# AdaLN block with attention and experts on one core: one maximum and one exponential instruction for two heads

## The chip, the cores and the metric

The kernel runs on one core of a Trainium2 chip. The metric is the time of one execution on the device in microseconds (us). The engines are TensorE (PE in the profile; its weight loads are PEld), VectorE (DVE), ScalarE (ACT), GpSimd (POOL) and SyncE (SP), which issues most of the transfers. Each runs its own list of instructions in order, and they wait for each other by semaphores. Matmul results go to PSUM, which has eight banks of 128 partitions x 512 fp32 values here.

## What is computed

A block of a transformer with eight sequences ("batches") of 256 tokens, width 256: a modulated layer norm, attention with 16 heads of 16 dimensions, a residual, a second modulated norm and a routed feed-forward part (14 experts, top 2, and a shared one). The change lies in the attention:

```python
q = Q.reshape(B, S, 16, 16).transpose(0, 2, 1, 3)      # k and v alike; B = 8, S = 256
scores = einsum('bhqd,bhkd->bhqk', q, k) / sqrt(16)
attn = softmax(scores, axis=-1)
out = einsum('bhqk,bhkd->bhqd', attn, v)
```

The softmax subtracts each row's maximum before the exponential; everything is fp32 in accuracy.

## The kernel before

The program has three stages: preparations and the first batches' projections, attention over eight batches, then routing and the experts. Only attention is touched.

**Two passes over the scores.** q and k are split into a high and a low part, stacked with partition rows 0 to 49 for the even heads and 64 to 113 for the odd ones (`qst`, `kst`, four stacks used in turn). For each head, TensorE makes the scores twice. The first pass has queries on the partitions, 128 x (2 x 256), in a bank `SM[e]` with e = head % 2 (`max_half`, L500). VectorE takes each query's maximum from it (`max_unit`, L1052) into `mx`. After a whole batch, the maxima are transposed (`turn_maxima`, L512), negated and split by ScalarE and VectorE (`keep_m_hi`, `keep_m_lo`), and a transfer places them as two more rows in the query stack (`place_maxima`). The second pass, with keys on the partitions, so gives scores less their maximum in a bank `ST[e]` (`score_half`, L522). ScalarE takes the exponential of the 128 x 512 values (`exponential`, L864) into `probs`. `weigh` (L536) multiplies four heads' exponentials with the values, in 16 small matmuls.

**What a bank waits for.** `ST` and `SM` have two banks each, one for even and one for odd heads. TensorE fills one while the other is read: the scores of head n wait for `exp_done` of head n - 2 (`after(pe, exp_done, b*HEADS+h-1)`), and the maxima of head m for `max_done` of head m - 2.

**The order.** The order is written out by hand. All engines run the same loop over the batches b and heads h. The maxima run ahead of the scores: `maxima_at(step)` gives the heads whose maxima belong to a step. From step 5 on that is head step + LEAD, with LEAD = 23. In the first five steps there are two heads a step, since 18 (FIRST) are done before the loop. TensorE works in pairs of heads (h even): it interleaves one matmul of the maxima with one of the scores, for the first head and then for the second. Since LEAD is odd, a matmul of the maxima lies on the other group of rows than the scores beside it, except in the first steps. Behind each pair comes other work, called the filler of its step below. VectorE and ScalarE go head by head.

The steps are called P0, P2, ..., P14 by the h of their pair. Fillers on TensorE:

| step | filler |
|---|---|
| P0 | `turn_tokens` of batch b+3 (4 transposes), `weigh(b-1, 3)` |
| P2 | `project_k` of b+3 |
| P4 | `turn_output` of b-1 |
| P6 | `weigh(b, 0)` |
| P8 | `turn_back` of b-1, `project_v` of b+2 |
| P10 | `turn_maxima` of b+1, `weigh(b, 1)` |
| P12 | `project_out` of b-1, `weigh(b, 2)` |
| P14 | `project_q` of b+3 |

In batch 0, P4, P6 and P8 have the modulation rows (`modulation_rows`, L450) in place of some of these, and P12 has only its weighing. From batch 5 on `turn_tokens`, `project_k` and `project_q` are over, from batch 6 on `project_v` too. The maxima end at step P8 of batch 6. From P12 of batch 6 on, the second norm's transposes (`turn_second`) and the router are put between the heads.

VectorE has its own fillers between maxima: parts of the split (`keep_q_lo` at h = 0, `keep_k_lo` at h = 7), `statistics2` at h = 3, `weighed_by_sum` at h = 5 and 6, `keep_v` at 10, `keep_m_lo` at 11, `statistics` at 12, `keep_attention` at 14, and in batch 0 `modulation_rows` (nine small operations, L1015 to L1022) at h = 12, ahead of `statistics`.

SyncE's transfers into the stacks wait for the splits; the pair P0 of a batch also waits for `mrow_in`, the transfer that places the maxima.

## Time and profile before

| | |
|---|---|
| median of 3 runs | 461.47 us (459.38 to 463.6) |
| the profiled execution | 461.21 us |
| its span in the trace | 459.3 us |
| TensorE busy | 397.9 us, 87% of the span |
| VectorE busy | 270.2 us, 59% |
| ScalarE busy | 169.6 us, 37% |
| 128 maxima on VectorE (L1052) | 85.0 us |
| 128 exponentials on ScalarE (L864) | 72.1 us |
| attention's scores (L522), first and last start | 49.7 and 227.4 us |

The busy time is a share of the whole span, over stages with different limits. Which engine bounds attention is seen where waits end last, and in the chain of work that ended last: the trace is followed back from the last instruction, at each step to what released it. In the timeline a row is a start, a duration, the engine, the line, what is written from what, and in brackets how long the engine stood before and for whom; rows of one line that follow each other are merged (x4 is four). Matmuls overlap each other, so a start of the next instruction says more than an end.

### The profile page before, as it was taken

The numbers are of one execution on the slowest core, as the hardware profiler recorded it, in microseconds if no ns is written. First come the engines' busy times: TensorE is split into PE (matmuls) and PEld (weight loads), VectorE is DVE, ScalarE is ACT, GpSimd is POOL, SyncE is SP. The second block draws the span as 40 slices with busy tenths as digits, with TensorE's granted clock in tenths as the row PEclk, the third lists the DMA queues.
The fourth block names the chain that finished last, engine by engine and source line by source line (L and its number), as shares of the span: only waits on it lengthen the run. The fifth ranks groups of instructions, "written<-read, shape, count | busy, mean of one in ns | idle before, by whom it ended". The sixth has DMA issues, their size and how long they took to land.

```text
span 459.3 us, 7233 instructions
## 1 busy us (share of the span) xinstructions
PE 397.9 (87%) x2357; PEld 273.3 (60%) x2357; DVE 270.2 (59%) x587; ACT 169.6 (37%) x357; POOL 200.2 (44%) x217
## 2 busy tenths in 40 slices
PE   7969797999999999899887999989999999999300
PEld 7836443666666656566454476576777777776300
DVE  6566647487786868735436639614555655444593
ACT  2210434557575666545322522312222222321330
POOL 4120004207292525441005372257777777774272
PEclk9785789799999999999879999989999999999855
DMA  7496703354342704118008407213333333341772
GB/s 252 100 174 189 135 3 92 89 117 117 71 138 51 180 24 101 49 13 282 1 0 302 185 23 151 48 55 95 103 103 97 102 103 105 97 111 59 254 234 72
DMA packets 37816, 51.41 MB, mean 112 GB/s; under 512 B 4942, under 2 KB 32846, under 8 KB 37526
## 3 DMA queue, kind: packets, MB, share of 16 engines
q1 hardware_dynamic: 32502, 38.37, 32.1%
q0 software_dynamic: 4320, 11.80, 8.5%
q10 hardware_dynamic: 960, 0.79, 0.6%
q8 instruction: 21, 0.34, 0.3%
q14 instruction: 13, 0.11, 0.1%
HBM read 27.97 MB, written 10.13 MB: 83 GB/s over the span
## 4 chain that ended last, share of the span: by engine, by line
PE 74%; DVE 15%; issue 3%; DMA 3%; SPq 2%; ACT 1%; POOL 0%; DVEq 0%; POOLq 0%; ACTq 0%
PE bank L781 11%; PE bank L705 9%; PE bank L796 9%; PE bank L500 8%; PE bank L463 7%; PE bank L536 5%; DVE mx L1052 5%; PE bank L719 4%; PE bank L564 4%; PE bank L488 3%; DVE wgu L1351 3%; PE bank L789 2%; PE bank L522 2%; PE bank L771 2%; PE bank L587 2%
## 5 line engine op out<-in xcount | busy, mean ns | idle before, releaser
L1052 DVE TENSOR_REDUCE mx<-bank 128x2 f32<-128x512 f32 x128 | 85.0, 684 | 47.4 <-PE bank L500 46.2
L864 ACT ACTIVATE probs<-bank 128x512 f32<-128x512 f32 x128 | 72.1, 597 | 56.0 <-PE bank L522 55.8
L500 PE MATMUL bank<-kst,qst 48*128 48x256 f32 x256 | 58.9, 342 | 15.9 <-DVE mx L1052 12.4
L500 PEld LDWEIGHTS bank<-kst,qst 48*128 48x128 f32 x256 | 38.2, 201 | 44.4 <-DVE mx L1052 22.7
L781 PE MATMUL bank<-wgu,hbT 128*128 x180 | 60.9, 461 | 0.6 <-ACT hbT L950 0.6
L1475 POOL DMA_INDIRECT chosen<-ob,dest x45 | 44.9, 998 | 19.5 <-issue 10.7
L522 PE MATMUL bank<-qst,kst 50*128 50x256 f32 x256 | 51.8, 321 | 0.9 <-ACT probs L864 0.9
L1465 POOL DMA_INDIRECT gathered<-h_rows,tok x45 | 44.6, 992 | 16.6 <-issue 14.8
L1307 DVE TENSOR_TENSOR hg<-bsil,bank 128x176 f32<-128x176 f32 x45 | 15.2, 338 | 55.4 <-ACT bsil L959 46.4
L796 PE MATMUL bank<-wd,hgT 96*128 x180 | 46.4, 379 | 0.6 <-DVE hgT L1327 0.6
L796 PEld LDWEIGHTS bank<-wd,hgT 96*128 96x128 f32 x180 | 33.9, 189 | 12.7 <-issue 3.8
L536 PE MATMUL bank<-probs,vst 128*32 128x256 f32 x512 | 36.6, 401 | 1.2 <-ACT probs L864 1.2
L781 PEld LDWEIGHTS bank<-wgu,hbT 128*128 128x128 f32 x180 | 30.7, 190 | 10.4 <-issue 0.8
L522 PEld LDWEIGHTS bank<-qst,kst 50*128 50x128 f32 x256 | 33.8, 188 | 3.5 <-ACT probs L864 1.8
L959 ACT ACTIVATE bsil<-bank 128x176 f32<-128x176 f32 x45 | 14.3, 317 | 48.4 <-PE bank L781 48.4
L1394 POOL TENSOR_TENSOR att<-att,mod 128x512 f32<-128x512 f32 x6 | 7.6, 1269 | 56.0 <-DVE att L1091 56.0
L950 ACT ACTIVATE hbT<-bank 128x256 f32<-128x256 f32 x45 | 17.2, 384 | 33.0 <-PE bank L771 33.0
L312 POOL TENSOR_TENSOR sgT<-sgT,sup 128x512 f32<-128x512 f32 (+1 forms) x12 | 15.4, 1279 | 30.8 <-ACT sup L920 29.6
L719 PE MATMUL bank<-sd,sgT 128*128 128x256 f32 (+1 forms) x96 | 23.3, 402 | 0.5 <-DVE ob L1337 0.5
L1337 DVE COPY ob<-bank 128x256 f32<-128x256 f32 x45 | 19.0, 423 | 7.0 <-PE bank L796 7.0
L705 PE MATMUL bank<-h2Ta,sgu 128*128 128x512 f32 (+1 forms) x48 | 22.6, 621 | 0.0
L536 PEld LDWEIGHTS bank<-probs,vst 128*32 128x32 f32 x512 | 13.9, 112 | 13.9 <-issue 5.9
(184 smaller groups left out, 669.2 us busy)
## 6 DMA issues: line engine op xcount, KB each, us to landing
wgu<-in_wgu SPq DMA_DIRECT2D x2, 2464.0 KB
wgu<-chosen SPq DMA_DIRECT2D x8, 512.0 KB, 7.6
qst<-qk_hi SPq DMA_DIRECT2D x28, 128.0 KB, 3.1
kst<-qk_hi SPq DMA_DIRECT2D x28, 128.0 KB, 4.0
mod<-mod_scr SPq DMA_DIRECT2D x8, 384.0 KB, 3.9
wd<-in_wd SPq DMA_DIRECT2D x2, 1232.0 KB
h_rows<-h SPq DMA_DIRECT2D x8, 256.0 KB, 5.6
out<-x SPq DMA_DIRECT2D x8, 256.0 KB, 2.2
```

Of the source, the lines that this page charges most:

```text
L463: mm = pe.matmul(out[:, c * SEQ:(c + 1) * SEQ], w[:, k, c * P:c * P + P], hT[b % 2][:, k, :], start=(k == 0), stop=(k == KC - 1))
L500: mm = pe.matmul(SM[e][:, qt * SEQ:(qt + 1) * SEQ], qst[b % STACKS][rows, pair, qt * P:qt * P + P], kst[b % STACKS][rows, pair, :], start= ...
L522: mm = pe.matmul(ST[e][:, kt * SEQ:(kt + 1) * SEQ], kst[b % STACKS][rows, pair, kt * P:kt * P + P], qst[b % STACKS][rows, pair, :], start= ...
L536: mm = pe.matmul(PV[32 * j:32 * j + 32, (g % 2) * SEQ:(g % 2 + 1) * SEQ], vst[b % 3][:, kt, 4 * g + j, :], probs[:, (g % 2) * 4 + j, kt, : ...
L705: mm = pe.matmul(GATE_UP[j % 2][side][0:rows, :], sgu[:, k, at:at + rows], h2T(k, slice(c * CHUNK, (c + 1) * CHUNK)), start=(k == 0), stop ...
L719: mm = pe.matmul(DOWN[half][:, t * HID:(t + 1) * HID], sgT[c % 2][0:rows, m, tok:tok + P], sd[0:rows, m, :], start=(m == 0), stop=(m == 2))
L781: mm = pe.matmul(GU[u][:, 0:2 * INTER], hbT[u][:, k, :], wgu[:, k, ds(e, 1), :].rearrange("p o n -> p (o n)"), start=(k == 0), stop=(k == ...
L796: mm = pe.matmul(OUT[u][:, 0:HID], hgT[u][:, s, :], wd[:, s, ds(e, 1), :].rearrange("p o n -> p (o n)"), start=(s == 0), stop=(s == 1))
L864: act.activation(probs[:, (g % 2) * 4 + j], ST[h % 2][:], ACT.Exp).then_inc(exp_done, 1)
L1052: dve.tensor_reduce(mx[b % 2][:, :, at], SM[e][:].rearrange("p (t k) -> p t k", t=TPB), AX.X, ALU.max).then_inc(max_done, 1)
L1465: pool.indirect_dma_start(hb[n % GATHERS], None, h2_rows, bass.IndirectOffsetOnAxis(ap=tok[:, n:n + 1], axis=0)).then_inc(hb_in[n % GATHER ...
L1475: pool.indirect_dma_start(chosen, bass.IndirectOffsetOnAxis(ap=dest[:, n:n + 1], axis=0), ob[n % 4][:], None).then_inc(ob_out[n % 4], 16)
```

## The change

`ST` and `SM` are now the halves of two tensors of two banks each, `scores` and `maxima`, at the same place in PSUM. The other banks stay. VectorE takes the maxima of a pair in one instruction over both banks (128 x 1024 read, 128 x 4 written), ScalarE the exponentials of a pair in one (128 x 1024). Each raises its semaphore by 2. TensorE raises `psMax` and `psS` by 2 behind the pair's last matmul of each sort. The first matmul of a pair's maxima waits until the maximum of the pair before is done, and the first of its scores until the exponential of the pair before is done. Within a pair the maxima go odd head first, the scores even head first. LEAD is 22, so that pairs of maxima start at an even head. The first steps are P0 with pairs 18 and 20, P2 with 22 and 24, P4 with 26; the second pair of a step has its own four matmuls, without scores beside it. VectorE and ScalarE do the pair's instruction at even h, ahead of everything that stood between the two heads.

```diff
-LEAD = 23
+LEAD = 22
...
-        bank = [ctx.enter_context(nc.psum_tensor(f"bank{i}", [P, 512], F32)) for i in range(8)]
-        ST, SM, PV = bank[0:2], bank[2:4], bank[4]
+        scores, maxima = (ctx.enter_context(nc.psum_tensor(name, [P, 2, 512], F32)) for name in ("scores", "maxima"))
+        ST, SM = [scores[:, e, :] for e in range(2)], [maxima[:, e, :] for e in range(2)]
...
-                return (FIRST + 2 * step, FIRST + 2 * step + 1)
+                return (FIRST + 2 * step, FIRST + 2 * step + 2)
...
+            def max_of_pair(m, e, qt):
+                b, h = m // HEADS, m % HEADS
+                if e == 1 and qt == 0:
...
+                    after(pe, max_done, m)
...
+                if e == 0 and qt == TPB - 1:
+                    mm.then_inc(psMax, 2)
...
+            def score_of_pair(b, h, e, kt):
+                if e == 0 and kt == 0:
...
+                    after(pe, exp_done, b * HEADS + h)
...
+                if e == 1 and kt == TPB - 1:
+                    mm.then_inc(psS, 2)
...
-                        ahead_of = maxima_at(b * HEADS + h) + maxima_at(b * HEADS + h + 1)
+                        pairs = maxima_at(b * HEADS + h)
                         for i in range(2):
-                            for kt in range(TPB):
-                                for m in ahead_of[i:i + 1]:
-                                    max_half(m // HEADS, m % HEADS, kt)
-                                score_half(b, h + i, kt)
-                        for m in ahead_of[2:]:
-                            max_unit(m)
+                            for t in range(TPB):
+                                for m in pairs[:1]:
+                                    max_of_pair(m, 1 - i, t)
+                                score_of_pair(b, h, i, t)
+                        for m in pairs[1:]:
+                            for i in range(2):
+                                for t in range(TPB):
+                                    max_of_pair(m, 1 - i, t)
...
-            def exponential(b, h):
+            def exponentials(b, h):
                 g, j = h // 4, h % 4
-                act.wait_ge(psS, b * HEADS + (h + 1))
+                act.wait_ge(psS, b * HEADS + (h + 2))
...
-                act.activation(probs[:, (g % 2) * 4 + j], ST[h % 2][:], ACT.Exp).then_inc(exp_done, 1)
+                at = (g % 2) * 4 + j
+                act.activation(probs[:, at:at + 2].rearrange("p j t q -> p j (t q)"), scores[:], ACT.Exp).then_inc(exp_done, 2)
...
+            def max_pair(m):
+                b, pair = m // HEADS, m % HEADS // 2
...
+                dve.wait_ge(psMax, m + 2)
+                dve.tensor_reduce(mx[b % 2][:].rearrange("p t (e r) -> p e t r", e=2)[:, :, :, pair],
+                                  maxima[:].rearrange("p e (t k) -> p e t k", t=TPB), AX.X, ALU.max).then_inc(max_done, 2)
```

The order of the instructions shows what that moves. TensorE around the end of batch 0, before: the last pair (P14), the projection of queries (`wq`), and the first pair of batch 1. `kst,qst` are the maxima, `qst,kst` the scores.

```order
L500 MATMUL bank<-kst,qst 128x256 [waits max_done]
L522 MATMUL bank<-qst,kst 128x256 [waits exp_done]
L500 MATMUL bank<-kst,qst 128x256
L522 MATMUL bank<-qst,kst 128x256
L500 MATMUL bank<-kst,qst 128x256 [waits max_done]
L522 MATMUL bank<-qst,kst 128x256 [waits exp_done]
L500 MATMUL bank<-kst,qst 128x256
L522 MATMUL bank<-qst,kst 128x256
L463 MATMUL bank<-hT,wq 128x256 [waits m_lo,hT_done]
L463 MATMUL bank<-hT,wq 128x256 x3
L500 MATMUL bank<-kst,qst 128x256 [waits max_done]
L522 MATMUL bank<-qst,kst 128x256 [waits exp_done,mrow_in]
```

The same place in the changed kernel (its line numbers are its own):

```order
L525 MATMUL maxima<-kst,qst 128x256 [waits max_done]
L536 MATMUL scores<-qst,kst 128x256 [waits exp_done]
L525 MATMUL maxima<-kst,qst 128x256
L536 MATMUL scores<-qst,kst 128x256
L525 MATMUL maxima<-kst,qst 128x256
L536 MATMUL scores<-qst,kst 128x256
L525 MATMUL maxima<-kst,qst 128x256
L536 MATMUL scores<-qst,kst 128x256
L465 MATMUL bank<-hT,wq 128x256 [waits m_lo,hT_done]
L465 MATMUL bank<-hT,wq 128x256 x3
L525 MATMUL maxima<-kst,qst 128x256 [waits max_done]
L536 MATMUL scores<-qst,kst 128x256 [waits exp_done,mrow_in]
```

The matmuls stay in their places; the two waits in the middle of the pair are gone, and those at its head now ask for both heads of the pair before.

VectorE from P10 to P12 of batch 0, before: the maxima of heads 33, 34 and 35 around `keep_v` (`vst`) and `keep_m_lo` (`mrow`), then the first modulation rows.

```order
L1052 TENSOR_REDUCE mx<-bank 128x2 [waits psMax]
L1041 TENSOR_TENSOR vst<-bank,bvb 128x32x16 [waits psV]
L1052 TENSOR_REDUCE mx<-bank 128x2 [waits psMax]
L1058 SCALAR_TENSOR_TENSOR mrow<-bank,mrow 16x256 [waits mrow_in,m_hi]
L1052 TENSOR_REDUCE mx<-bank 128x2 [waits psMax]
L1015 TENSOR_SCALAR h<-h 8x256 [waits mod_raw]
L1016 TENSOR_SCALAR h<-h 8x256
```

The changed kernel there: the maxima of heads 32 and 33 in one, and those of 34 and 35 in one.

```order
L1078 TENSOR_REDUCE mx<-maxima 128x2x2 [waits psMax,psM]
L1059 TENSOR_TENSOR vst<-bank,bvb 128x32x16 [waits psV]
L1084 SCALAR_TENSOR_TENSOR mrow<-bank,mrow 16x256 [waits mrow_in,m_hi]
L1078 TENSOR_REDUCE mx<-maxima 128x2x2 [waits psMax]
L1033 TENSOR_SCALAR h<-h 8x256 [waits mod_raw]
L1034 TENSOR_SCALAR h<-h 8x256
```

Before, the maxima up to head 35 stand ahead of the modulation rows, and pair P14 of TensorE asks for head 36 in its second half. Now pair P14 asks for heads 34 and 35 only.

## Rows read from the trace of the kernel before

**Rows 1.** The page: chain that ended last, share of the span by engine.
```profile
PE 74%; DVE 15%; issue 3%; DMA 3%; SPq 2%; ACT 1%; POOL 0%; DVEq 0%; POOLq 0%; ACTq 0%
```
**Rows 2.** The page: groups; shapes, count | busy us, mean ns | idle before.
```profile
L1052 DVE TENSOR_REDUCE mx<-bank 128x2 f32<-128x512 f32 x128 | 85.0, 684 | 47.4 <-PE bank L500 46.2
L1337 DVE COPY ob<-bank 128x256 f32<-128x256 f32 x45 | 19.0, 423 | 7.0 <-PE bank L796 7.0
```
**Rows 3.** Timeline (start, duration, engine, line), pair P14 of batch 1.
```profile
103.69 0.38 PE L500 MATMUL bank<-kst,qst 48*128 48x256 f32 x1
...
104.16 0.28 PE L500 MATMUL bank<-kst,qst 48*128 48x256 f32 x1
104.23 0.69 DVE L1052 TENSOR_REDUCE mx<-bank 128x2 f32<-128x512 f32 x1 [1.51 <-PE bank L500]
104.27 1.08 ACT L864 ACTIVATE probs<-bank 128x512 f32<-128x512 f32 x2 [2.71 <-PE bank L522]
104.36 1.59 PEld L463 LDWEIGHTS bank<-hT,wq 128*128 128x128 f32 x8
```
**Rows 4.** Timeline, end of batch 5: a maximum, and the pair that waits.
```profile
186.69 0.69 DVE L1052 TENSOR_REDUCE mx<-bank 128x2 f32<-128x512 f32 x1 [2.44 <-PE bank L500]
...
187.44 0.18 PEld L500 LDWEIGHTS bank<-kst,qst 48*128 48x128 f32 x1 [0.75 <-DVE mx L1052]
```
**Rows 5.** Timeline, batch 2: P0, P2, P4, P6, P8, its filler, P10.
```profile
106.29 0.38 PE L500 MATMUL bank<-kst,qst 48*128 48x256 f32 x1
...
108.54 0.38 PE L500 MATMUL bank<-kst,qst 48*128 48x256 f32 x1
...
111.59 0.38 PE L500 MATMUL bank<-kst,qst 48*128 48x256 f32 x1
...
113.28 0.38 PE L500 MATMUL bank<-kst,qst 48*128 48x256 f32 x1
...
115.05 0.38 PE L500 MATMUL bank<-kst,qst 48*128 48x256 f32 x1
...
116.44 0.66 PE L557 MATMUL bank<-ident,On 128*128 128x128 f32 x4
...
118.75 0.38 PE L500 MATMUL bank<-kst,qst 48*128 48x256 f32 x1
```
**Rows 6.** Timeline of PE, batch 1: P10, P12, its projection, its weighing.
```profile
97.86 0.38 PE L500 MATMUL bank<-kst,qst 48*128 48x256 f32 x1
...
99.85 0.38 PE L500 MATMUL bank<-kst,qst 48*128 48x256 f32 x1
...
100.77 1.99 PE L564 MATMUL bank<-wo,OnT 128*128 128x256 f32 x8
102.69 1.07 PE L536 MATMUL bank<-probs,vst 128*32 128x256 f32 x16
```
**Rows 7.** Chain in order of time (start, us, what), end of batch 0.
```profile
75.54 0.60 DVE mx L1052
...
80.03 0.59 DVE mx L1052
...
81.45 3.71 PE bank L463 x8
```
**Rows 8.** Timeline of PE, batch 0, pair P14, second half.
```profile
80.66 0.58 PE L500 MATMUL bank<-kst,qst 48*128 48x256 f32 x1 [3.44 <-DVE mx L1052]
```
**Rows 9.** Timeline: P0 of batch 5, P8 and P12 of batch 6.
```profile
168.97 0.38 PE L500 MATMUL bank<-kst,qst 48*128 48x256 f32 x1
...
195.50 0.38 PE L500 MATMUL bank<-kst,qst 48*128 48x256 f32 x1
...
198.96 0.57 PE L522 MATMUL bank<-qst,kst 50*128 50x256 f32 x4
```
**Rows 10.** Stretches: length, busy us of PE, PEld, DVE, ACT, POOL; PEclk, DMA share, GB/s.
```profile
78.75:85.25 6.50, 4.59 (x14) 3.18 (x14) 3.11 (x9) 0.60 (x1) 0.94 (x2) 0.50 0.27 71
...
170.00:174.50 4.50, 3.73 (x42) 2.26 (x33) 4.47 (x12) 3.73 (x7) 1.50 (x3) 1.00 0.54 144
```

28 lines of the change are left out of this document (17 added, 11 removed).

## The prediction

> **What bounds the kernel now.** I read the chain of work that ended last first. TensorE holds 74% of it and VectorE 15% [rows 1], so time is won only where TensorE has nothing to do, or where VectorE holds it. The change touches one stage, the attention of eight batches, from 49 to 228 us. There the program is eight steps a batch (h = 0, 2, ..., 14): a pair of heads (four matmuls for maxima, four for scores), then other matmuls, the filler of that step. The maximum is VectorE's costliest group and the readers of scores and maxima set when the banks are free [rows 2].
>
> Next I read the timeline, for one step that nothing holds. The pair starts at 103.69 and TensorE goes on at 104.36, so a pair is 0.67 us. Its last maxima matmul ends at 104.16 + 0.28 = 104.44, which is 0.75 behind the start; VectorE starts 0.03 behind such an end. ScalarE does its two exponentials in 1.08, from 0.58 behind the start (the second head's scores end 0.24 later than the first's) [rows 3]. When VectorE is what TensorE waits for, the weight load follows the end of the maximum by 0.06 (186.69 + 0.69 = 187.38, then 187.44) [rows 4].
>
> Then the steps of a batch, by the starts of the pairs in batches 1 and 2 [rows 5, 6]. Free steps: P0 108.54 - 106.29 = 2.25; P4 113.28 - 111.59 = 1.69; P10 99.85 - 97.86 = 1.99; P12's filler 103.69 - 100.77 = 2.92, with the pair 3.59. A weighing (16 matmuls) is 1.00 (102.69 to 103.69), so P6 would be 1.67 free. A projection is 1.93 (104.36 to 106.29), so P2 and P14 would be 2.60. P8's filler is 2.31 (116.44 to 118.75), so P8 would be 2.98. In the trace P2 takes 3.05, P6 1.77, P8 3.70: there the second head of the pair waits. Batches 1 to 4 together take 168.97 - 85.16 = 83.81 [rows 7, 9].
>
> Last, the chain in order of time shows one place where VectorE alone holds the program, in batch 0 at h = 12. It has taken head 35's maximum by 75.54 + 0.60 = 76.14, then works through the modulation rows and a statistics until 80.03, and only then takes head 36's [rows 7]. TensorE needs that one inside pair 14 and has stood 3.44 us for it at 80.66 [rows 8]. It finishes the pair, projects queries for 3.71 us (at the half clock that the stand brought) and starts batch 1 at 81.45 + 3.71 = 85.16 [rows 7].
>
> **The change, part by part.**
>
> *The hop.* Both readers now take a whole pair, and a pair's first matmul waits for the whole maximum of the pair before it. So two pair starts are apart by at least a hop: 0.78 (last maxima matmul, start of VectorE) + the merged maximum + 0.06. The merged maximum is not in the trace. One alone is 0.683 [rows 2]; queued behind another it adds 0.60 [rows 7], so two take 1.28, the upper bound. A copy of 256 elements takes 0.423 and this reduction of 512 takes 0.683 [rows 2], so 256 more elements cost about 0.26 and 512 more 0.52: 1.20. I take 1.22. The hop is 2.06. The exponential's hop is 0.82 (0.58 + 0.24) + 1.05 (two in a row take 1.08) + 0.1 (my estimate for the way back, 0.06 at VectorE) = 1.97, always shorter.
>
> The Trainium skill ("VectorE: DVE Perf Modes", section "The TRN2 errata — SBUF-src ops pay a fixed extra latency per instruction") gives (N + 151)/0.96 ns for an fp32 operation, thus 1.22 us for 1024 elements and 1.38 for two of 512; by it a merge saves 0.16 a pair. The trace bears out the first figure's form at 512 (0.683 against 0.69), but not the saving where instructions are queued (0.60 each, so two in 1.28). By 1.22 the total below is 458.0, by 1.28 it is 23 x 0.06 = 1.4 more.
>
> What I count as saved on VectorE and ScalarE themselves is therefore nothing: neither is the bound outside the hop.
>
> *Batches 1 to 4.* Steps: 2.25 + 2.60 + 2.06 (P4) + 2.06 (P6) + 2.98 + 2.06 (P10) + 3.59 + 2.60 = 20.20. The waits of the second head (P2, P8) are gone. The fillers hide the hop, except for 0.37, 0.39 and 0.07 in three steps; without them every step would be 2.06 at least. VectorE's other work stands behind one maximum and before the next. In P4 and P6, the steps without slack, it is a reciprocal of 16 elements and a product of 256, at most twice the 0.423 of 256 elements [rows 2], so 0.85, most of it under the 0.78 that the next pair needs first. What waits behind pair 4's and pair 6's first matmul is the whole queue of TensorE, and with it ScalarE; that is why the hop counts in full. 83.81 - 4 x 20.20 = 3.0 saved.
>
> *Batch 0.* VectorE now takes heads 34 and 35 together, ahead of the modulation rows, and pair 14's maxima (36, 37) wait only for that. Pair 14 and the projection, now at the full clock, pass by 76.14 + 0.06 + 0.67 + 1.93 = 78.8, under VectorE's work. Behind it comes one merged maximum and batch 1 starts at 80.03 + 1.22 + 0.06 = 81.31 instead of 85.16: 3.85 saved. This takes VectorE's long piece to start when it does now. The early steps move both ways: two pairs of maxima alone, without a second bank, cost a hop each where two single ones overlapped; the third extra unit of step 4 is gone. I set this to nothing, with a bound of two single maxima, 1.4, either way.
>
> *Batch 5.* Keys and queries are no longer projected, so P2 and P14 have no filler and TensorE stands 2.06 - 0.67 = 1.39 at each. Steps: 2.06 x 4 + 2.98 + 2.06 + 3.59 + 2.06 = 18.93, against 187.44 - 168.97 = 18.47 [rows 4, 9]: 0.46 lost. *Batch 6.* Four hops, 8.24, against 195.50 - 187.44 = 8.06: 0.18 lost. From there only scores are left; P8 to P12 is 1.97 + 0.45 (four score matmuls alone, my estimate) + 1.3 (transposes and weighing, 1.99 - 0.67 of P10) = 3.7 against 198.96 - 195.50 = 3.46 [rows 9]: 0.24 lost. In batch 7 transposes of the second norm, the router, a weighing or the output projection stand behind each pair but the last, and behind the last the weighing waits for both exponentials as it does now: nothing.
>
> Sum without the clock: -3.85 - 3.0 + 0.46 + 0.42 = -6.0.
>
> *The clock.* At 78.75 to 85.25 the granted clock is 0.50 (1.2 of 2.4 GHz), with the stand of 3.44 us before and in it; from 170.00 to 174.50, with TensorE busy 3.73 of 4.5 us and standing the rest in pieces, it stays 1.00 [rows 10]. The new program stands from 78.8 to 81.3 in batch 0, and for 1.39 + 0.39 out of 4.12 us in the steps P14, P0, P2 of batches 5 and 6. Both lie between those rows. A low stretch of 6.5 us costs at most half of itself, 3.3, at least nothing where waits cover it. For batch 0 I take 1.6, for batches 5 and 6 together 1.2 (one step P4 at half clock is 1.69 x 1.92 = 3.3 instead of 2.06; the 1.92 is 3.71 against 1.93 for a projection). Total: -6.0 + 1.6 + 1.2 = -3.2.
>
> The profiled execution took 461.21 us (span 459.3), 0.26 under the median of 461.47. 461.2 - 3.2 = **458.0**.
>
> **The rivals.**
> - *The clock stays up* in both places: 461.2 - 6.0 = 455.2. For it: 170 to 174.5. Against it: the stand in batch 0 is 2.5 in one piece. Chance 0.15.
> - *The merged maximum costs two full ones*, 1.37: the hop occurs 12 times in batches 1 to 4, 6 in batch 5, 4 in batch 6, once in batch 0. 23 x 0.15 = 3.4, giving 461.4. For it: nothing here reads two banks in one instruction. Against it: the queued 0.60. Chance 0.10.
> - *Batch 0 gives nothing*: VectorE's long piece starts later by what the early steps lose, or pair 0 of batch 1 is held by its other wait, the transfer of the maxima into the stack. 458.0 + 3.85 = 461.9. Chance 0.10.
> - *Slower*: TensorE stands in every step of batch 5 and of the first half of batch 6, and the clock stays at half through it. Batch 5's own work is 8 x 0.67 + 9.55 = 14.9; at 1.92 times that, 28.6 instead of 18.9, thus 458.0 + 9.7 = 467.7. It decides (over 1% slower) from 7.8 us lost, thus most of batch 5. For it: the stands. Against it: at half clock each step's work covers the hop, so TensorE stands no more, and in the trace it came back at 85.25. Chance 0.08.
> - My forecast, one or both low stretches of usual length: chance 0.57, of which about a quarter (only one) lies below 456.9.
>
> **How the numbers follow.** A measurement of this kernel can tell about 1% from no change. Faster than that means below 456.9: 0.15 + 0.15 = 0.30. Slower: 0.08. Within: 0.62. The range runs from the clock that stays up, 455.0, to the merged maximum at its dearest, 461.5.
>
> **What would show it.** In the profile of the changed kernel: a merged maximum of 1.20 to 1.28 us and an exponential of 1.03 to 1.08; pair starts at least 2.06 apart and P2 and P8 without a wait in batches 1 to 4, 20.2 a batch; batch 1 starting at about 81; TensorE standing near 1.4 at P2 and P14 of batch 5; the attention's last score 3 us earlier. Wrong if the modulation rows start well after 76.1, if a merged maximum takes 1.37 or more, if steps other than P4, P6, P10 wait in batches 1 to 4, or if the clock's row shows more than two low stretches between 85 and 200.

## The result and the profile after

The changed kernel is slightly slower, not faster: a median of 467.22 us (462.59 to 470.37, 18 timings) against 462.11 us of the kernel before (459.38 to 463.6, 18 timings beside them). The ratio is 1.0087, with a 95% interval of 1.0057 to 1.0116. The ratios and intervals here and below are not taken from the medians, and they leave out timings more than 1.5% above the fastest of the same kernel (here 470.37). The forecast was 458.0, with a range of 455.0 to 461.5, so the time lies above the range; of the rivals only the one that forecast slower lies near it.

The 18 timings lie in two groups, and no reading makes sense without them: six from 462.6 to 463.6, twelve from 466.8 to 470.4. The kernel before has one group. The profiled execution belongs to the lower group: 463.58 us, with a span of 461.7. The lower group, 463.0 in its median, lies above the range as well. A trace of the upper group is needed too; the first experiment gives it.

The page of the profile after, its line of the span, TensorE's busy time, the chain that ended last, and the groups (count | busy us, mean ns | idle before) of the merged maximum, the merged exponential and the matmuls of the maxima:

```profile
span 461.7 us, 7197 instructions
...
PE 394.3 (85%) x2357; PEld 272.1 (59%) x2357; DVE 267.2 (58%) x532; ACT 165.0 (36%) x293; POOL 200.0 (43%) x217
...
PE 71%; DVE 16%; DMA 4%; issue 4%; SPq 2%; ACT 1%; DVEq 0%; POOL 0%; ACTq 0%
...
L1078 DVE TENSOR_REDUCE mx<-maxima 128x4 f32<-128x1024 f32 x55 | 67.3, 1224 | 45.7 <-PE maxima L525 45.7
L881 ACT ACTIVATE probs<-scores 128x1024 f32<-128x1024 f32 x64 | 65.5, 1023 | 71.1 <-PE scores L536 65.9
...
L525 PE MATMUL maxima<-kst,qst 48*128 48x256 f32 x220 | 43.7, 324 | 15.6 <-DVE mx L1078 14.7
```

and the matmuls of the maxima on the page of the kernel before:

```profile
L500 PE MATMUL bank<-kst,qst 48*128 48x256 f32 x256 | 58.9, 342 | 15.9 <-DVE mx L1052 12.4
```

Against [rows 1, 2] the merged instructions do what was asked of them: a maximum of two heads takes 1.224 us where two single ones take 2 x 0.684, and VectorE's whole busy time falls from 270.2 to 267.2, ScalarE's from 169.6 to 165.0. TensorE's busy time falls as well, from 397.9 to 394.3. The span grows by 2.4 all the same, so TensorE stands more: it waits 14.7 us for the 55 merged maxima, where it waited 12.4 for all 128 single ones (the 18 maxima made ahead of the loop stay single).

**Where the time went.** The pair starts cut both traces into the same pieces. The right column is a trace of the upper group (the changed kernel, run again, 465.82 us). All in us:

| stretch, between starts of pairs | before | after | after, upper group |
|---|---|---|---|
| start of the span to P0 of batch 0 | 49.44 | 51.10 | 49.21 |
| batch 0 | 35.65 | 30.48 | 31.94 |
| batches 1 to 4 | 83.88 | 84.70 | 83.17 |
| P0 of batch 5 to P14 of batch 6 | 34.85 | 40.23 | 39.80 |
| P14 of batch 6 to P14 of batch 7 | 23.33 | 21.74 | 27.97 |
| from there to the end | 232.15 | 233.45 | 231.81 |
| span | 459.3 | 461.7 | 463.9 |

Batch 0 gains 5.2 and 3.7, where 3.85 was forecast. Batches 1 to 4 give almost nothing. Batches 5 and 6 lose about 5 us. In the trace of the upper group batch 7 loses 4.6 more; in this one of the lower it gains 1.6. The first and the last row differ by 1 to 4 us between executions, of one kernel too (the first is 49.2 to 52.8 in the five traces of the changed kernel), and I read nothing out of them.

**Batches 1 to 4.** The timeline of TensorE in batch 3 (start, us, engine, line, operation, count, and in brackets the idle time and its releaser), first matmul of P4, P6, P8, P10, P12, P14 and the next P0, with the filler of P8:

```profile
129.59 0.38 PE L525 MATMUL maxima<-kst,qst 48*128 48x256 f32 x1
...
131.71 0.38 PE L525 MATMUL maxima<-kst,qst 48*128 48x256 f32 x1 [0.36 <-DVE mx L1078]
...
133.83 0.39 PE L525 MATMUL maxima<-kst,qst 48*128 48x256 f32 x1 [0.39 <-DVE mx L1078]
...
134.50 0.66 PE L571 MATMUL bank<-ident,On 128*128 128x128 f32 x4
135.24 1.99 PE L490 MATMUL bank<-wv,hT 128*128 128x256 f32 x8
137.16 0.38 PE L525 MATMUL maxima<-kst,qst 48*128 48x256 f32 x1
...
139.31 0.38 PE L525 MATMUL maxima<-kst,qst 48*128 48x256 f32 x1
...
142.91 0.38 PE L525 MATMUL maxima<-kst,qst 48*128 48x256 f32 x1
...
145.51 0.38 PE L525 MATMUL maxima<-kst,qst 48*128 48x256 f32 x1
```

P4, P6 are 2.12 (131.71 - 129.59, 133.83 - 131.71), both ended by the merged maximum; P8 is 3.33, P10 2.15, P12 3.60, P14 2.60. The second heads wait no more. VectorE beside it, with its own waits:

```profile
130.43 1.23 DVE L1078 TENSOR_REDUCE mx<-maxima 128x4 f32<-128x1024 f32 x1 [0.42 <-PE maxima L525]
...
132.55 1.23 DVE L1078 TENSOR_REDUCE mx<-maxima 128x4 f32<-128x1024 f32 x1 [0.28 <-PE maxima L525]
133.69 0.25 DVE L1106 RECIPROCAL rs<-bank 128x16 f32<-128x16 f32 x1
133.97 0.42 DVE L1110 TENSOR_TENSOR On<-bank,rs 128x256 f32<-128x256 f32 x1
134.32 0.87 DVE L1053 SCALAR_TENSOR_TENSOR qk_lo<-bank,bqk,qk_hi 128x256 fp32r<-128x256 f32 x2
...
135.24 1.59 PEld L490 LDWEIGHTS bank<-wv,hT 128*128 128x128 f32 x8 [0.32 <-DVE qk_lo L1053]
```

A hop is 130.43 - 129.59 = 0.84 from the pair's start to the start of the maximum, then 1.23, then 0.05 until the next pair: 2.12. VectorE starts at 0.84 behind the pair's start and not at 0.78. (The last maxima matmul of the pair ends 0.73 behind the start by the profile, so VectorE starts 0.11 behind that end, where 0.03 was taken; why is not shown.) And the last line is a wait that was not in the prediction. `project_v` uses the bank that `keep_k_lo` (L1053) reads; VectorE stands idle 0.28 until the maxima of the pair in P6 are there, reduces them, and only then comes to the reciprocal, the product and `keep_k_lo`, which ends at 135.19. TensorE's filler of P8 takes 137.16 - 134.50 = 2.66 instead of 2.31 of before [rows 5].

Is `keep_k_lo` later than it was? Counted from P8's start it is not: it ends at 135.19 - 133.83 = 1.36, and in batch 2 of the kernel before at 1.59 (116.64 - 115.05). But there TensorE came to `project_v` only at 1.88 (116.93), since the second head had waited in the pair. With that wait gone it would come at about 1.1, and finds the next one. Batch 5 bears this out: no keys are split there any more, the filler is the same, and its P8 takes 2.98 to 2.99 in the traces in which the clock is up there.

**Batch 0.** The chain in order of time (start, us, what) at its end, and TensorE's timeline behind it:

```profile
75.46 1.23 DVE mx L1078
76.68 0.19 DVE h L1033
...
80.42 1.12 DVE mx L1078
...
81.58 0.38 PE maxima L525
```

```profile
81.58 0.38 PE L525 MATMUL maxima<-kst,qst 48*128 48x256 f32 x1 [2.18 <-DVE mx L1078]
...
83.51 1.94 PE L550 MATMUL bank<-probs,vst 128*32 128x256 f32 x16
85.38 0.42 PE L525 MATMUL maxima<-kst,qst 48*128 48x256 f32 x1
```

VectorE takes heads 34 and 35 at 75.46, works through the modulation rows, and takes 36 and 37 at 80.42 (before: 80.03, [rows 7]). Batch 1 starts at 81.58 instead of 85.16 and TensorE has stood 2.18 us. The clock falls behind that stand: the weighing of 16 matmuls takes 1.94 instead of 1.07, and P0 of batch 1 is 85.38 - 81.58 = 3.80 long instead of 2.25.

**Batches 5 and 6.** TensorE's timeline: P2 and P4 of batch 5, P0 of batch 6, and P4 of batch 6, each with the stand of the step before it:

```profile
168.41 0.38 PE L525 MATMUL maxima<-kst,qst 48*128 48x256 f32 x1 [0.39 <-DVE mx L1078]
...
170.66 0.46 PE L525 MATMUL maxima<-kst,qst 48*128 48x256 f32 x1 [1.39 <-DVE mx L1078]
...
186.87 0.38 PE L525 MATMUL maxima<-kst,qst 48*128 48x256 f32 x1 [1.39 <-DVE mx L1078]
...
191.87 0.58 PE L525 MATMUL maxima<-kst,qst 48*128 48x256 f32 x1 [1.39 <-DVE mx L1078]
```

The stretches behind these stands, and what lies between (us, busy us of PE, PEld, DVE, ACT, POOL with counts; granted clock, DMA share, GB/s):

```profile
170.75:174.25 3.50, 3.50 (x22) 2.94 (x24) 2.58 (x7) 1.20 (x2) 2.42 (x4) 0.51 0.92 190
174.25:187.75 13.50, 11.63 (x120) 7.68 (x122) 8.22 (x10) 6.43 (x8) 3.70 (x4) 1.00 0.21 62
188.00:198.00 10.00, 8.61 (x66) 5.24 (x56) 6.67 (x12) 4.39 (x5) 6.91 (x8) 0.50 0.01 2
198.25:228.75 30.50, 27.35 (x254) 19.14 (x252) 14.47 (x34) 14.11 (x17) 4.77 (x7) 1.00 0.36 112
```

The granted clock is 0.50 (1.2 of 2.4 GHz) for 3.5 us right behind the stand at P2 of batch 5, and for 10 us behind the stand at P14 of batch 5, with a further stand of 1.39 inside. The kernel before has no low stretch from 85.5 to 218.75 us; on either side of that it has those of 78.75 to 85.5 [rows 10] and 218.75 to 222.

### The profile page after: what moved, and what is told of

Its sections match the earlier page's. It is cut to its first block, busy times and chain, and to the rows that moved or that the text cites. A ratio compares the mean times of both kernels' runs of the same rounds, so it can differ in the third digit from the quotient of the medians.

```text
span 461.7 us, 7197 instructions
## 1 busy us (share of the span) xinstructions
PE 394.3 (85%) x2357; PEld 272.1 (59%) x2357; DVE 267.2 (58%) x532; ACT 165.0 (36%) x293; POOL 200.0 (43%) x217
## 3 DMA queue, kind: packets, MB, share of 16 engines
HBM read 27.97 MB, written 10.13 MB: 83 GB/s over the span
## 4 chain that ended last, share of the span: by engine, by line
PE 71%; DVE 16%; DMA 4%; issue 4%; SPq 2%; ACT 1%; DVEq 0%; POOL 0%; ACTq 0%
PE maxima L797 11%; PE bank L812 8%; DVE mx L1078 6%; PE bank L465 6%; PE maxima L525 6%; PE bank L721 5%; PE bank L550 4%; PE scores L721 4%; PE bank L735 3%; PE bank L578 3%; PE bank L490 3%; PE scores L536 3%; DVE wgu L1378 3%; PE bank L805 2%; PE scores L787 2%
## 5 line engine op out<-in xcount | busy, mean ns | idle before, releaser
L1078 DVE TENSOR_REDUCE mx<-maxima 128x4 f32<-128x1024 f32 x55 | 67.3, 1224 | 45.7 <-PE maxima L525 45.7
L881 ACT ACTIVATE probs<-scores 128x1024 f32<-128x1024 f32 x64 | 65.5, 1023 | 71.1 <-PE scores L536 65.9
L797 PE MATMUL maxima<-wgu,hbT 128*128 x180 | 62.4, 470 | 0.6 <-ACT hbT L968 0.6
L525 PE MATMUL maxima<-kst,qst 48*128 48x256 f32 x220 | 43.7, 324 | 15.6 <-DVE mx L1078 14.7
L525 PEld LDWEIGHTS maxima<-kst,qst 48*128 48x128 f32 x220 | 31.8, 202 | 37.6 <-DVE mx L1078 28.0
L536 PE MATMUL scores<-qst,kst 50*128 50x256 f32 x256 | 46.9, 322 | 0.6 <-ACT probs L881 0.6
L797 PEld LDWEIGHTS maxima<-wgu,hbT 128*128 128x128 f32 x180 | 31.2, 193 | 10.9 <-issue 1.4
L536 PEld LDWEIGHTS scores<-qst,kst 50*128 50x128 f32 x256 | 33.4, 197 | 2.3 <-ACT probs L881 1.3
L968 ACT ACTIVATE hbT<-scores 128x256 f32<-128x256 f32 x45 | 17.3, 384 | 33.5 <-PE scores L787 33.4
L735 PEld LDWEIGHTS bank<-sd,sgT 128*128 128x128 f32 (+1 forms) x96 | 18.1, 190 | 4.3 <-issue 1.0
```

Of the source, the lines that this page charges most:

```text
L525: mm = pe.matmul(SM[e][:, qt * SEQ:(qt + 1) * SEQ], qst[b % STACKS][rows, h // 2, qt * P:qt * P + P], kst[b % STACKS][rows, h // 2, :], st ...
L536: mm = pe.matmul(ST[e][:, kt * SEQ:(kt + 1) * SEQ], kst[b % STACKS][rows, h // 2, kt * P:kt * P + P], qst[b % STACKS][rows, h // 2, :], st ...
L735: mm = pe.matmul(DOWN[half][:, t * HID:(t + 1) * HID], sgT[c % 2][0:rows, m, tok:tok + P], sd[0:rows, m, :], start=(m == 0), stop=(m == 2))
L797: mm = pe.matmul(GU[u][:, 0:2 * INTER], hbT[u][:, k, :], wgu[:, k, ds(e, 1), :].rearrange("p o n -> p (o n)"), start=(k == 0), stop=(k == ...
L881: act.activation(probs[:, at:at + 2].rearrange("p j t q -> p j (t q)"), scores[:], ACT.Exp).then_inc(exp_done, 2)
L1078: dve.tensor_reduce(mx[b % 2][:].rearrange("p t (e r) -> p e t r", e=2)[:, :, :, pair], maxima[:].rearrange("p e (t k) -> p e t k", t=TPB) ...
```

## The experiments

In every text below, dummies are transposes of the identity into bank B, which nobody reads at that time; they only keep TensorE busy where it would stand. The names in the tables are the labels.

### The changed kernel again: what is the upper group?

The changed kernel itself, without an edit: three single executions with a trace each, and four timings with a trace of one.

> The changed kernel once more, unchanged, for a second trace. Its 18 timings lie in two groups, six from 462.6 to 463.6 us and twelve from 466.8 to 470.4; the trace at hand is of the first group (463.58). Theory clock (the half clock in batches 5 and 6, brought on by TensorE's stands of 1.4 us, is what costs): an execution of the second group shows one more or a longer stretch at half clock between 80 and 200 us, 4 us more, with every wait of the first trace as it was. Theory hop (the waits for the merged instructions themselves): the stretches at half clock are the same in both groups, and the 4 us lie in waits.

> The changed kernel once more, unchanged, for a trace of an execution of its second group (466.8 to 470 us). Theory clock: such a trace shows 4 to 5 us more in a stretch at half clock somewhere between 160 and 235 us, and the distances of the pairs outside of it as in the first traces (20.8 us a batch in batches 2 to 4). Theory hop: the distances themselves are longer.

> As again2; one of the two should fall into the second group, since 12 of 18 timings did.

> The changed kernel, unchanged, timed on the chip of the other three as their control: 461.5 to 470, in two groups as before (one near 463, one near 468).

Measured: 461.75, 469.48 and 465.82 us in the single executions (the first is of the lower group again), and 466.13 in the median of four (463.45, 465.47, 466.79, 469.5; before beside them 462.08, ratio 1.0107, interval 1.0059 to 1.0156). The traces of 469.48 and 465.82 both have what those of 461.75 and 463.58 haven't: the granted clock is at half for 17 us, in batch 7. The windows of the third trace (465.82 us):

```profile
169.00:175.75 6.75, 6.75 (x48) 4.59 (x46) 4.17 (x9) 2.05 (x2) 5.73 (x6) 0.51 0.60 136
192.75:196.25 3.50, 3.50 (x32) 1.92 (x28) 2.06 (x4) 1.02 (x1) 3.37 (x3) 0.52 0.00 0
...
206.50:223.50 17.00, 16.95 (x95) 12.11 (x95) 6.72 (x18) 4.58 (x5) 2.20 (x3) 0.50 0.58 195
```

In 17.00 us TensorE gets through 95 matmuls and is busy 16.95; the same window of the first profile after has 142 at a clock of 1.00 and 15.33 us busy. So this is no stand that keeps the clock low: by the profile, whose ends of matmuls are modelled, TensorE is hardly idle in it, and it stays at half. Its cost is the row of the table: P14 of batch 6 to P14 of batch 7 takes 27.97 (and 27.96 in the other trace) instead of 21.74, thus 6.2 us. It begins at the step between batches 6 and 7. TensorE's timeline of the same trace there:

```profile
203.11 1.08 PE L601 MATMUL maxima<-route_w,h2Ta 128*128 128x28 f32 x8
204.12 0.50 PE L536 MATMUL scores<-qst,kst 50*128 50x256 f32 x4
204.55 0.66 PE L590 MATMUL maxima<-ident,h 128*128 128x128 f32 x4
205.99 1.63 PE L601 MATMUL maxima<-route_w,h2Ta 128*128 128x28 f32 x8 [0.78 <-DVE h2Ta L1139]
```

The router's matmuls wait 0.78 us for VectorE's copy of the second norm; the eight of them then take 1.63 instead of 1.08. The first profile after has the same stand of 0.78 at the same place (208.39) and the clock stays up there. The stand is a condition, then, and something decides on top of it. In the trace of 463.45, of the lower group, a shorter low stretch lies there, from 207.25 to 217.5, and the piece takes 24.96; this execution loses less in batches 5 and 6 (37.20). So an execution of the lower group can have a low stretch in batch 7 too, and the group follows from the whole loss.

### Which of the two merges is it?

*The maximum alone.* The exponential goes head by head again:

```diff
             def score_of_pair(b, h, e, kt):
-                if e == 0 and kt == 0:
+                if kt == 0:
...
-                    after(pe, exp_done, b * HEADS + h)
+                    after(pe, exp_done, b * HEADS + h + e - 1)
...
-                act.activation(probs[:, at:at + 2].rearrange("p j t q -> p j (t q)"), scores[:], ACT.Exp).then_inc(exp_done, 2)
+                act.activation(probs[:, (g % 2) * 4 + j], ST[h % 2], ACT.Exp).then_inc(exp_done, 1)
```

> Only the maximum takes two heads (with LEAD 22); exponentials and scores go head by head as before. Theory clock, and theory hop alike: the maximum's hop of 2.12 us is the longer of the two, so stands and time stay those of the changed kernel, 463 to 468, the same two groups. Rival (the merged exponential costs it): time falls to that of the kernel before or below, 458 to 462, and the stands at P2 and P14 of batch 5 shrink.

*The exponential alone.* The maximum goes head by head again, 23 heads ahead:

```diff
-LEAD = 22
+LEAD = 23
...
-                        pairs = maxima_at(b * HEADS + h)
+                        ahead_of = maxima_at(b * HEADS + h) + maxima_at(b * HEADS + h + 1)
...
-                    if h % 2 == 0:
-                        for m in maxima_at(b * HEADS + h):
-                            max_pair(m)
+                    for m in maxima_at(b * HEADS + h):
+                        max_unit(m)
```

> Only the exponential takes two heads; maxima head by head with LEAD 23. Theories clock and hop: its hop of 1.97 us is hidden behind two maxima, batch 1 starts at 85 as before, time that of the kernel before, 461 to 463, one group. Rival (the merged exponential costs it): 464 to 468.

Measured, with the kernel before at 461.58 on the same chip: the exponential alone 461.89 (458.94 to 464.03), ratio 1.0004 (0.9967 to 1.0041), one group, like the kernel before. The maximum alone 464.70, ratio 1.0022 (0.9977 to 1.0067), with the two groups: five timings from 461.0 to 462.4, five from 467.0 to 469.5. That ratio leaves out four of the five upper timings; over all ten the mean is 465.0 against 461.65, 1.007. So the merged exponential alone changes nothing in the time, and the slower time and the second group come with the merged maximum.

Inside attention both merges do something. With the exponential alone batches 1 to 4 take 82.84 us instead of 83.88, and P0 of batch 5 to P14 of batch 6 takes 35.91 instead of 34.85, so the one pays for the other. With the maximum alone P2 of batches 2 to 4 still takes 3.03 to 3.04 us, and 2.59 to 2.60 with both merged: the second head's scores wait there for an exponential, which nobody asks for in the middle of a merged pair. With the maximum alone, P2 of batch 2:

```profile
106.99 0.18 PEld L536 LDWEIGHTS scores<-qst,kst 50*128 50x128 f32 x1 [0.27 <-ACT probs L880]
```

TensorE's waits (engine, line waited for: total, times, longest) from 85 to 232 us show where the 1.39 us come from. With the maximum alone:

```profile
PE maxima L525 <- DVE mx L1076: 9.0, 16, 1.4
```

and the longest entry with the exponential alone, where the waits of 1.4 are gone:

```profile
PE scores L524 <- ACT probs L867: 2.3, 5, 0.7
```

### Do the stands of 1.39 us bring the clock down?

Eight dummies where TensorE would stand 1.39 us, three times (the waits make the use of bank B safe and have long been met):

```diff
+                    if (b, h) in ((5, 2), (5, 14), (6, 2)):
+                        pe.wait_ge(k_lo, 16)
+                        if (b, h) != (5, 2):
+                            pe.wait_ge(v_done, 8)
+                        for _ in range(8):
+                            pe.transpose(B[:, 0:P], ident[:], ident[:])
```

> The changed kernel with eight unused 128 x 128 transposes (1.2 us at full clock) in each of the three steps where TensorE stands 1.4 us with nothing behind its pair: P2 and P14 of batch 5, P2 of batch 6. Theory clock: TensorE stands 0.2 there instead of 1.4, the granted clock stays at 1.00 from 86 to 205 us, and the time falls by the 3 to 6 us that these stretches cost, to 459 to 462, in one group. Theory hop: the pairs start at the same distances, 2.12, the time stays at 463 to 468 or grows by what the transposes add.

Measured: 463.77 (461.24 to 464.7, ten timings without a gap), ratio 1.0036 (1.0002 to 1.0070). The time is above the 459 to 462 that was expected if the clock is the cause, and lies where it was expected if the waits are; only the trace, of the slowest of the ten, tells them apart. P0 of batch 5 to P14 of batch 6 takes 36.56 us instead of 40.23, 38.95, 39.78, 39.80 and 37.20 in the five traces of the unchanged kernel (37.20 where only one low stretch, of 3.5 us, lies in it). Its windows:

```profile
170.00:186.00 16.00, 14.43 (x141) 10.01 (x142) 11.19 (x18) 8.17 (x11) 5.90 (x6) 1.00 0.38 101
186.00:204.00 18.00, 15.62 (x161) 10.47 (x157) 10.43 (x19) 9.63 (x12) 8.76 (x9) 1.00 0.02 4
205.00:222.00 17.00, 16.95 (x95) 12.12 (x95) 6.73 (x18) 4.58 (x5) 2.20 (x3) 0.50 0.58 195
```

The clock stays at 1.00 all through batches 5 and 6: the stands were what brought it down, and what that costs is 0.6 to 3.7 us, in four of five traces at least 2.4. The waits themselves remain, and that is the rest: 36.56 - 34.85 = 1.7. And the 17 us in batch 7 are there in this trace as well, with the same 95 matmuls, so they don't come from the stands of batches 5 and 6.

### Is batch 7's stretch tied to the merge?

VectorE's modulation rows are spread over two steps, in the changed kernel and in the kernel before. In the changed kernel this leaves 0.99 us, at P2 of batch 1, of the stand of 2.18 behind batch 0, and moves all behind it to an earlier time, without touching batches 5 to 7:

```diff
-                    if h == 12 and b == 0:
-                        modulation_rows()
-                    if h == 12 and b + 5 < BATCH:
+                    if h in (12, 14) and b == 0:
+                        modulation_rows(h // 2 - 6)
+                    if h == (14 if b == 0 else 12) and b + 5 < BATCH:
                         statistics(b + 5)
```

(in the kernel before with 15 for 14 in the last condition; `modulation_rows(n)` does the rows of one of the two gates, the last of its nine operations with the second).

> The changed kernel with VectorE's modulation rows cut in two: the first gate's four operations at h = 12 of batch 0, the second's five and the statistics at h = 14, so behind the merged maximum of pair 14. Theory: TensorE's stand of 2.2 us ahead of batch 1 and the 3.4 us at half clock behind it go, together 2.2 + 1.5 = 3.7 us less up to batch 5, thus 459 to 464 in two groups as before. Rival (something else holds pair 0 of batch 1, as the transfer of the maxima): batch 1 starts no earlier than 80.5 us and the time falls by under 1 us.

> The kernel before with the same cut (first gate at h = 12, second at h = 14, statistics at h = 15), single maxima and exponentials. Theory: the stand of 3.44 us goes and with it the 6.5 us at half clock; a batch 0 that ends 5 to 6 us earlier, time 455 to 458. So what the changed kernel wins in batch 0 has to do with the place of this long piece, not with merged instructions. Rival: the stand only moves to another step, and the time falls by under 2 us.

Measured, beside 462.55 of the kernel before: the changed kernel 456.99, 465.76, 465.83, 468.22; the kernel before with its rows spread 457.29, 459.02, 465.99, 466.67. No merged instruction is in the latter, and of its four timings two lie 8 us above the others, and lose all that is gained. Its one trace is of the lower group (459.02; batch 0 takes 33.40 us instead of 35.65, where a gain of 5 to 6 was expected, and P14 of batch 6 to P14 of batch 7 21.74 instead of 23.33), so I have not seen the 17 us in it; the mean granted clock of its timings, 0.917 and 0.920 in the lower group and 0.895 and 0.899 in the upper, fits them. The upper group is no property of the merged instruction, then. It can occur when the program behind batch 0 is moved.

The trace of the changed kernel with spread rows (465.83) is of its upper group, and it has no stretch of 17 us. P14 of batch 6 to P14 of batch 7 takes 24.94, with two low stretches of 3 us, and P0 of batch 5 to P14 of batch 6 takes 42.08, more than in any trace of the unchanged kernel, with low stretches from 169.25 to 175.75 and here:

```profile
193.00:203.00 10.00, 9.85 (x64) 5.49 (x65) 3.88 (x7) 5.11 (x7) 4.85 (x4) 0.50 0.01 4
```

So an execution comes to the upper group by what all its low stretches cost together; the long one in batch 7 is only one way there.

### All stands filled

The three of above, and dummies at the stands of batches 6 and 7 (`keep_busy(n)` is n of them), in the changed kernel. In batch 7 that is 2 at h = 2, 4 ahead of `turn_back` and 8 at h = 13; the text of the expectation gives these counts otherwise.

```diff
+            def keep_busy(n):
+                for _ in range(n):
+                    pe.transpose(B[:, 0:P], ident[:], ident[:])
...
                     if h == 8 and b >= 1:
+                        if b == LAST:
+                            keep_busy(4)
                         turn_back(b - 1)
+                    if (b, h) == (6, 8):
+                        pe.wait_ge(v_done, 8)
+                        keep_busy(5)
...
                         if h in (13, 15):
+                            if h == 15:
+                                keep_busy(8)
                             router(h // 2 - 6)
                     if b == LAST:
+                        if h in (2, 13):
+                            keep_busy((2, 0, 8)[(h == 13) * 2])
...
+            keep_busy(8)
             weigh(LAST, 3)
```

> stands_filled, with unused transposes also where TensorE stands from P8 of batch 6 on: 5 behind the pair there, 8 ahead of the router of tile group 1, 2, 4 and 8 in batch 7, 8 ahead of the last weighing. Theory clock: the 17 us at half clock in batch 7 that stands_filled and the second group show come from the stands ahead of the router; with them filled the granted clock stays at 1.00 from 86 to 228 us, and the time is 458 to 460, in one group. Rival (the clock falls in batch 7 because the router's 28-column matmuls are narrow, whatever fills the stands): the stretch at half clock stays, 463 to 466.

The same with the modulation rows spread:

> The same with VectorE's modulation rows cut in two (first gate at h = 12, the rest and the statistics at h = 14 of batch 0). Theory clock: no stretch at half clock from 67 to 228 us, 3 us less than all_filled, 455 to 457. Rival: as all_filled, the fall in batch 7 stays, 460 to 464.

And the kernel before with the rows spread and the dummies of batches 6 and 7 (it has no stand in batch 5 to fill):

> The kernel before, single maxima and exponentials, with the rows cut in two and the unused transposes of batch 6 (P8 on) and 7. Two of four timings of the cut alone were 466 to 467. Theory clock: those had the long stretch at half clock in batch 7; with its stands filled they go, time 455 to 458 in one group. If merging is worth something once the clock is out of the way, all_filled_split is the faster by up to 1 us (4 x 0.12 won in batches 1 to 4, 1.7 lost in 5 and 6 say the opposite: this one faster by 1 us).

Measured on one chip, with 462.08 for the kernel before and 466.13 for the changed kernel (four timings each, seven of before):

| kernel | median us | lowest, highest | ratio to before (95%) |
|---|---|---|---|
| all_filled | 457.96 | 457.70, 458.88 | 0.9913 (0.9883 to 0.9943) |
| all_filled_split | 453.60 | 452.63, 455.80 | 0.9827 (0.9786 to 0.9868) |
| before_split_tail | 455.24 | 454.20, 455.73 | 0.9840 (0.9809 to 0.9872) |

One group each. With TensorE kept busy, the changed kernel is at 458.0, to the tenth what I had forecast; that is chance, since the dummies are not in the forecast. The windows of all_filled over batches 6 and 7 (batch 5 is at 1.00 as well):

```profile
186.00:204.00 18.00, 16.44 (x170) 11.49 (x167) 10.42 (x19) 9.61 (x12) 8.76 (x9) 1.00 0.02 4
204.00:228.00 24.00, 23.02 (x217) 16.47 (x216) 13.25 (x33) 10.72 (x13) 4.14 (x6) 1.00 0.45 140
```

and the place at which the long stretch begins in the trace further up, with eight dummies (L608) where the stand of 0.78 was:

```profile
203.10 0.66 PE L590 MATMUL maxima<-ident,h 128*128 128x128 f32 x4
203.59 1.04 PE L608 MATMUL bank<-ident 128*128 128x128 f32 x8
204.54 1.07 PE L601 MATMUL maxima<-route_w,h2Ta 128*128 128x28 f32 x8
```

The router follows without a stand and takes 1.07. P14 of batch 6 to P14 of batch 7 is 21.74. The same router matmuls are run as before, so they alone don't bring the clock down, and the rival of the expectation is out. The spreading then adds another 4.4 (457.96 to 453.60; 3 were expected). Batch 1 starts at 77.24 instead of 81.35, of which 1.87 lies ahead of batch 0 in this execution; batch 0 itself takes 29.08 instead of 31.32, and batches 1 to 4 84.20 instead of 84.73. The chain in order of time at that place, with the maximum of heads 36 and 37 now in the middle of the modulation rows:

```profile
73.37 1.23 DVE mx L1099
74.59 0.19 DVE h L1053
...
75.81 1.21 DVE mx L1099
77.01 0.20 DVE h L1053
```

### How much belongs to which stand?

The dummies of batches 6 and 7 alone in the changed kernel; the same in the kernel before (the edit of before, without the three places of 1.39 us); and the best version once more, the edits of all_filled_split unchanged.

> The changed kernel with the unused transposes of batch 6 (P8 on) and batch 7 only; the stands at P2 and P14 of batch 5 and P2 of batch 6 stay. Theory clock: no long stretch in batch 7, so the second group goes, but batches 5 and 6 still cost 3 to 4 us more than in all_filled: 460.5 to 462. Rival (batch 7 alone made the difference): 458, as all_filled.

> The kernel before with the same unused transposes of batch 6 (P8 on) and 7, nothing else. Theory: it has its stretches at half clock at 218.75 to 222 and 229 to 235.75 removed, 2 to 3 us less than the kernel before, 459 to 460. All_filled at 458.0 is then 1 to 2 us faster: batch 0's 3.6 less 1.5 for the half clock behind it, 0.5 won in batches 1 to 4, 1.7 lost in 5 and 6. Rival (merging wins nothing by itself): 458 or less.

> all_filled_split once more, timed in five rounds: 452.5 to 456, 0.982 of the kernel before; before_tail minus 5 us.

Measured, beside 462.34 for the kernel before (23 timings):

| kernel | median us | lowest, highest, timings | ratio to before (95%) |
|---|---|---|---|
| tail_only | 459.20 | 457.82, 461.73, 12 | 0.9951 (0.9928 to 0.9974) |
| before_tail | 457.74 | 456.64, 461.38, 12 | 0.9915 (0.9890 to 0.9940) |
| best | 454.29 | 452.30, 455.71, 6 | 0.9838 (0.9806 to 0.9869) |

The expectations were 460.5 to 462 for tail_only and 459 to 460 for before_tail, and both are faster; for before_tail the rival (458 or less, merging wins nothing by itself) came in. The upper group is gone from tail_only, in twelve timings, although its trace has the low stretches of batches 5 and 6. So in the unchanged kernel it takes the clock from P8 of batch 6 on to make an upper execution, as its traces had it. Of the 8 to 9 us between the changed kernel and the one with all filled, the dummies of batches 6 and 7 bring 6 to 8 and the three in batches 5 and 6 1 to 2 (by the ratios to the kernel before, 1.0087 or 1.0107, 0.9951 and 0.9913, 6.3 to 7.2 and 1.8; the medians, 459.20 against 457.96, are of different chips; the traces give 39.00 against 36.58 for their stretch, thus 2.4 in single executions).

The comparison that matters most for the change is before_tail with all_filled: 0.9915 and 0.9913 of the kernel before. With the clock up from batch 2 to batch 7 on both sides, the kernel with merged instructions and the one without take the same time, as far as timings on different chips can tell. On one chip and with the same dummies, tail_only is the slower by 1.5 us (459.20 against 457.74), and its intervals with the kernel before overlap those of before_tail. In the trace of all_filled batch 0 takes 4.3 us less than in the kernel before (31.32 against 35.65), batches 1 to 4, with the clock down behind the stand, 0.85 more, and batches 5 and 6 1.7 more. The 1.8 us that this leaves to the merge don't show in the medians; batch 0 itself differs by 2.2 us between executions with single maxima (below). And without the merge, spreading the modulation rows gives the gain of batch 0 as well (before_split_tail 455.24, all_filled_split 453.60 on the same chip; the intervals overlap). The best version, 1.6 to 1.7% faster than the kernel before in two measurements (0.9827 and 0.9838), owes it to the spreading and to the dummies.

## Why the prediction was wrong, step by step

- **The merged maximum**: right. 1.22 was taken and 1.224 measured, and the Trainium skill ("VectorE: DVE Perf Modes", section "The TRN2 errata — SBUF-src ops pay a fixed extra latency per instruction") gives 1.22 for 1024 elements by a formula that the page states for an fp32 add of two tensors; taken for this reduction, the trace agrees. The rival of 1.37 (461.4) is out. The exponential, 1.023 (a little under the 1.03 to 1.08 of the sign), sets no hop.
- **The hop**: 2.12 to 2.15, not 2.06. I took 0.78 from a pair's start to VectorE's start from a free pair with one maximum [rows 3]; for the pair it is 0.84. At 12 hops in batches 1 to 4 it is 12 x 0.07 = 0.8 us.
- **Batches 1 to 4**: the step that failed in kind. 3.0 were forecast; the traces without a low stretch there have 83.16 and 83.17 against 83.81, so 0.65. Beside the hop's 0.8, P8 is 3.33 and not 2.98: four times 0.35, 1.4 us. The sentence "In P4 and P6, the steps without slack, it is a reciprocal of 16 elements and a product of 256" looked at what lies between two maxima there, and did not follow the queue of VectorE on to `keep_k_lo`, for which `project_v` waits. The forecast took the whole wait out of P8 (3.71 to 2.98), but `keep_k_lo` had been done just in time for a TensorE that came late: of the 0.73, half is given back to the next wait. What I wrote would prove me wrong ("if steps other than P4, P6, P10 wait in batches 1 to 4") is what happened, at P8. Together 2.2 of the 2.35 that are missing.
- **Batch 0**: right. Forecast start of batch 1 at 81.31, measured 81.58 with a program that was 1.66 late when batch 0 began. Batch 0 takes 30.48 to 31.94 us in the five traces instead of 35.65, thus 3.7 to 5.2 gained against 3.85. In part that is luck. P14 gives 3.54 (8.38 to 4.84), P10 and P12 lose 0.37, and the steps P0 to P4, which the forecast had set to nothing, give 0.5 to 2.0 (13.6 to 15.1 us instead of 15.6). Batch 0 also differs between executions with single maxima: 34.70 in the run with the exponential alone and 36.90 in before_tail. The rival that batch 0 gives nothing is out.
- **The clock behind batch 0's stand**: right, 3.80 - 2.25 = 1.55 against 1.6, where it falls. In the two traces of 465.82 and 469.48 it doesn't fall there, and batches 1 to 4 take 83.17 and 83.16 instead of 84.7.
- **Stands in batches 5 and 6**: their size was right, 1.39 at all three places. The loss without the clock is 36.56 - 34.85 = 1.7, where 0.46 + 0.42 = 0.9 was forecast; ten hops longer by 0.06 to 0.19 each, 0.9 together, are the rest.
- **The clock in batches 5 and 6**: the mechanism was named, the term was too small. 1.2 was taken, one P4 at half clock; the traces show low stretches of 3.5 to 10 us, in four of five behind two of the three stands, and filling the stands gives back 2.4 to 3.7 in these four. I had weighed the row from 170 to 174.5 of before [rows 10], where a clock of 1.00 goes with TensorE standing in pieces of 0.8 out of 4.5 us in all, as half an argument against; a single stand of 1.39 behind one of 0.39 is another case.
- **Batch 7**: not in the prediction at all. "In batch 7 ... nothing": the change leaves its instructions as they are, and so I gave it no term. In both traces of the upper group its matmuls run at half clock for 17 us, which costs 6.2 us on work of 21.7; that the 12 upper timings of 18 all had it is not shown, but with the stands there filled none of twelve is left. It is the step with the largest cost, and not the only one: the lower group, at 463.0, is outside the range already, by the clock in batches 5 and 6 and by what batches 1 to 4 did not give.
- **The slower rival** ended on the right side for a wrong place. It had TensorE at half clock all through batch 5 (467.7, which counts the 1.2 of clock in 458.0 twice: 466.5); in no trace is batch 5 at half from end to end, and in the trace of the upper group 4.95 us are lost in batches 5 and 6 and 4.6 in batch 7.

The sum of the upper group's trace, against 461.21 for the one before: 461.21 - 3.7 (batch 0) - 0.7 (batches 1 to 4, no low stretch) + 4.95 (batches 5 and 6, clock in it) + 4.64 (27.97 - 23.33, where the kernel before pays 1.6 for a low stretch of its own) - 0.6 (what lies ahead and behind) = 465.8, the time of that execution.

**What stays open.** Why the kernel before has a clock that comes back in 3 us in batch 7 (218.75 to 222) and the moved programs one that stays down for 17. The same router stand of 0.78 is passed by both groups, and the same 95 matmuls follow in each of the three traces that have the long stretch. The kernel before has 81 timings in all the runs, and two of them, 465.6 and 466.0, lie where an upper group would be; I have no trace of these. That the clock depends on when the stands come, and that the merged maximum moves them in time, is argued and not shown; the run with spread rows in the kernel before fits it, without a trace of its upper group. Also open is a part of before_tail's gain of 4.6 us. Its trace shows 1.6 in batch 7 (21.74 against 23.33) and 1.5 behind the attention (230.6 against 232.15, where the low stretch that the kernel before has from 228.75 to 235.5 is gone), but it is of an execution of 460.15, 2.4 above the median, with 1.3 lost in batch 0.

## What to carry to other kernels

One instruction for two buffers saves its overhead but gives away the double buffering between producer and consumer. Here the producer, TensorE, is the bound in most steps, and a pair without enough other work costs one whole hop (production, merged instruction, way back). Where the consumer is the bound it may pay; no run here shows that. A wait that is taken away can uncover the next one, so follow each item in the consumer's queue to whoever waits for it.

A stall on TensorE was priced twice here: for itself, and for the clock that fell behind it in many executions, also in a place that the change never touched. Before shortening a kernel's path, look at the clock's row of several executions and at the spread of the timings, and if the medians hide two groups, take a trace of each.

Where TensorE must wait anyway, matmuls that nobody reads, as many as fit in the stand, were worth 4.6 us in the kernel before and 8 in the changed one.
